# GpSimd's addition of x1 to the output, ordered behind VectorE's activation scales

**Trace summary.** The page is one execution under the profiler, slowest core; times in us unless marked ns, Lnnn a source line. Parts: engine busy times, 40 slices in busy tenths (PEclk is TensorE's granted clock), DMA queues, the critical chain, the costliest instruction groups (busy, mean ns, idle before and its releaser), DMA issues.

```text
span 1444.4 us, 37249 instructions
## 1 busy us (share of the span) xinstructions
PE 1290.8 (89%) x12850; PEld 579.0 (40%) x12850; DVE 1214.2 (84%) x2743; ACT 1138.8 (79%) x1225; POOL 819.2 (57%) x1244
## 2 busy tenths in 40 slices
PE   5889999999999999999999999999999999999863
PEld 3333434444444444344444434444433434444332
DVE  7667988888898888898888889888889988888645
ACT  1788888888888888888888888888888888888831
POOL 5134655665655566565556566555656555665446
PEclk9899999999999999999999999999999999999975
DMA  5555556556655555655555565565556455556430
GB/s 182 163 177 177 154 169 189 172 155 199 189 150 184 174 167 167 205 170 161 181 182 161 175 206 153 164 190 177 154 192 199 143 181 183 167 161 190 117 76 31
DMA packets 174560, 241.48 MB, mean 167 GB/s; under 512 B 28336, under 2 KB 145200, under 8 KB 174512
## 3 DMA queue, kind: packets, MB, share of 16 engines
q1 hardware_dynamic: 140176, 206.78, 46.5%
q10 hardware_dynamic: 34336, 34.08, 7.6%
HBM read 154.80 MB, written 69.21 MB: 155 GB/s over the span
## 4 chain that ended last, share of the span: by engine, by line
PE 33%; DVE 30%; POOL 17%; issue 12%; ACT 3%; DMA 2%; SPq 2%; DVEq 1%; POOLq 0%; ACTq 0%
PE heads_ps L761 10%; PE scores_ps L748 6%; DVE diagonal L1340 5%; POOL xn L1086 5%; PE misc_ps L677 5%; POOL y_sb L1094 4%; DVE xscale L1304 4%; POOL ln_rstd L1068 4%; DVE x L1274 3%; PE misc_ps L633 3%; DVE v_sb L1225 3%; DVE ln_stats L1181 3%; PE misc_ps L604 2%; ACT probs L966 2%; DVE weighted L1248 2%
## 5 line engine op out<-in xcount | busy, mean ns | idle before, releaser
L966 ACT ACTIVATE probs<-scores_ps 128x1024 f32<-128x1024 f32 x768 | 766.8, 1028 | 121.0 <-PE scores_ps L748 118.1
L761 PE MATMUL heads_ps<-probs,v_sb 128*32 128x512 f32 x4096 | 518.7, 601 | 2.7 <-DVE heads L1237 2.0
L748 PE MATMUL scores_ps<-q_rep,k_rep 64*128 64x128 f16 (+2 forms) x5120 | 340.7, 252 | 72.1 <-DVE diagonal L1340 39.9
L1340 DVE TENSOR_TENSOR diagonal<-scores_ps,comp 128x1024 f32<-128x1024 f32 x256 | 311.6, 1217 | 82.6 <-PE scores_ps L748 82.2
L748 PEld LDWEIGHTS scores_ps<-q_rep,k_rep 64*128 64x128 f16 x5120 | 158.2, 94 | 398.1 <-ACT probs L966 177.2
L973 ACT ACTIVATE probs<-diagonal 128x2048 f32<-128x2048 f32 x128 | 246.2, 1923 | 0.0
L1103 POOL TENSOR_TENSOR q_hl<-weighted,q_hl 128x768 f16<-128x768 f32 x64 | 116.6, 1822 | 206.0 <-DVE q_hl L1255 206.0
L1061 POOL TENSOR_TENSOR ln_neg_mean<-zero,ln_moments 128x4 f32<-128x4 f32 (+1 forms) x131 | 26.5, 202 | 301.5 <-DVE ln_moments L1189 301.3
L761 PEld LDWEIGHTS heads_ps<-probs,v_sb 128*32 128x32 f32 x4096 | 94.4, 108 | 163.6 <-issue 160.9
L1237 DVE COPY heads<-heads_ps 128x512 f32<-128x512 f32 x128 | 87.7, 685 | 66.5 <-PE heads_ps L761 66.5
L1248 DVE SCALAR_TENSOR_TENSOR weighted<-misc_ps,edges 128x384 f32<-128x384 f32 x256 | 129.3, 547 | 6.8 <-PE misc_ps L633 6.3
(11 more groups left out here) (150 smaller groups left out, 1605.4 us busy)
## 6 DMA issues: line engine op xcount, KB each, us to landing
q_rep<-q_scratch SPq DMA_DIRECT2D x128, 384.0 KB, 4.1
k_rep<-k_scratch SPq DMA_DIRECT2D x256, 192.0 KB, 4.1
q_scratch<-q_hl SPq DMA_DIRECT2D x64, 384.0 KB, 2.6
k_scratch<-k_hl SPq DMA_DIRECT2D x64, 384.0 KB, 4.3
x_in<-in_L_attn_x_dram ACTq DMA_DIRECT2D x32, 512.0 KB, 3.7
heads_c<-heads SPq DMA_DIRECT2D x256, 64.0 KB, 2.3
den_spread<-den_scratch SPq DMA_DIRECT2D x256, 64.0 KB, 2.6
x_res<-in_L_attn_x_dram ACTq DMA_DIRECT2D x32, 512.0 KB, 4.7
```

Source lines behind the costliest of these rows:

```text
L748: ins = mm(scores_ps[:, place + par, at:at + n * P], k_rep[rows, pair, kv_, k_cols], q_rep[rows, pair, qv_, q_cols], start=True, stop=True)
L761: ins = mm(heads_ps[W32 * g:W32 * (g + 1), :], v_sb[:, b.slot, kt, at:at + W32], probs[:, quad % 2, g, kt, :], start=(kt == 0), stop=(kt = ...
L966: nc.scalar.activation(flat[:, :, at:at + S], scores_ps[:, place:place + 2, :], ACT.Exp, scale=EXP_SCALE).then_inc(off_probs, 1)
L1340: v.tensor_tensor(diagonal[:, quad % 2, 2 * two:2 * two + 2, :], scores_ps[:, place:place + 2, :], comp[:].rearrange("p t n -> p (t n)").u ...
```

**Timings so far.**

| | before |
|---|---|
| median of 3 runs | 1447.17 us (1446.94 to 1452.58) |
| the profiled execution's own time | 1446.26 us |
| its span | 1444.4 us |
| mean granted TensorE clock | 0.979 |
| TensorE matmuls busy | 1290.8 us (89%) |
| VectorE busy | 1214.2 us (84%) |
| ScalarE busy | 1138.8 us (79%) |
| GpSimd busy | 819.2 us (57%) |

**Computes.**

```python
def attn(x):                                   # x: [32, 512, 256]
    latent = (x @ Wk + x @ Wv) @ W_down_kv
    q, k, v = heads(x @ Wq), heads(latent @ W_up_k), heads(latent @ W_up_v)
    scores = clip(q @ k.T / 16) * decay        # decay: exp(-0.0001 * |i - j|)
    return softmax(clip(scores)) @ v @ Wo

def ffn(x):
    xh = x @ Hadamard
    scale = clip(max(abs(xh), -1), 1e-5) / 7   # one per token
    xq = clip(round(xh / scale), -8, 7) * scale
    return xq @ ternary(weight).T

x1  = x  + layernorm(attn(layernorm(x)))
out = x1 + layernorm(ffn(layernorm(x1)))
```

**Modification.** In the loop's iterations `add_out` waits for `square_ready` of batch i-2 before the addition. `square_ready` is raised by the last instruction of `act_scales`. In the closing steps after the loop, `add_out` is as before.

```diff
-            def add_out(b):
+            def add_out(b, scales_first=False):
                 m = ln[4]
                 pool.wait_ge(ln_ready[4], b.done)
...
                 ins.then_inc(ffn_normed, 1)
                 pool.wait_ge(ffn_normed, b.done)
+                if scales_first:
+                    pool.wait_ge(square_ready, b.other(1).done)
                 nc.gpsimd.tensor_tensor(out_sb[:, b.rows], out_sb[:, b.rows], x1[:, b.slot, b.rows], ALU.add).then_inc(out_ready, 1)
...
                     if present[group]:
-                        steps[name](b.other(DISTANCE_OF[group]), *part)
+                        steps[name](b.other(DISTANCE_OF[group]), *part, **({"scales_first": True} if name == "add_out" else {}))
```

**Effect.** Run time went down by 2.3%.

The changed kernel takes 1415.88 us (median of 4 runs, 1414.45 to 1418.34) against 1448.63 us of the kernel before (4 runs, 1446.94 to 1452.58). The ratio is 0.977, with a 95% interval of 0.975 to 0.980, so it is 2.3% faster.

What follows compares the result with a forecast made beforehand. The prediction took TensorE, back to back at nearly full clock, as the bound. 29 stops of 1.29 us give 37 us, less 4 given back: 1447 less about 33 is 1414 us, range 1403 to 1430.

Steps and rivals of the forecast that it cites:

- xscale is held, not working: VectorE's 128x4 multiplication takes 2.23 us because GpSimd's addition to out_sb holds it up; apart, it should take about 0.17 us.
- The diagonal product is not held by the addition it now overlaps: VectorE's diagonal product reads PSUM, so overlapping GpSimd's moved addition should leave it at 1.22 us.
- TensorE gets back only its own stop: Before the score matmuls: 1.29 us regained in each of 29 iterations, 37 us, though VectorE regains 2.06 us each.
- The stop is due to the diagonal product: TensorE's 39.9 us idle before the score matmuls was put down to VectorE's diagonal product ending 2 us late.
- About 4 us are given back in TensorE's wait for the normalized heads: Wo matmuls, coming earlier, wait a few tenths for heads_c where its DMA lands later; 4 us taken off the gain.
- The way to no gain: TensorE, 1.3 us early, waits for heads_c each iteration, paced by the denominators' DMA; about 1450 us, chance of same time 0.06.
- The feared delay by the later addition: Within the no-gain case, GpSimd's later addition delays the denominators' DMA chain to heads_c by a further 0.1 us.

**Why the prediction was right.**

The main cause is shown: in the kernel before, VectorE's xscale instruction was held up by GpSimd's addition, 2.23 us instead of 0.17, in 28 of the loop's iterations. The two results behind it, VectorE's diagonal product and ScalarE's xscale_inv, came some 2 us late, and TensorE's score matmuls stood still some 1.3 us for them each time. The change keeps the two instructions apart, and TensorE's wait for the diagonal product fell from 39.9 to 3.9 us. The forecast was 1414 us in a range of 1403 to 1430; 1415.88 was measured.

- **xscale is held, not working.** Right. After the change its median is 170 ns. It is also 170 ns when only the addition is moved behind the heads' normalization, without any new wait (1415.41 us, ratio 0.977). With the addition left in place and the diagonal product put ahead of xscale, xscale began 1.65 us after the addition, took 0.76 us and ended 0.04 us behind it. This is what the Trainium skill states on the page "SBUF — State Buffer", in "Who interferes with whom": VectorE and GpSimd share a port pair, whichever starts first keeps it for its whole instruction, and a `tensor_scalar` is among the VectorE operations that can ask for it. The traces agree with that, with the 2.23, 0.76 and 0.17 us above.
- **The diagonal product is not held by the addition it now overlaps.** Right: 1.22 us before and after. The same section says that a VectorE instruction with at most one SBUF input, outside the modes that take both ports, does not contend; the product has one input in PSUM, and the 1.22 us agree.
- **TensorE gets back only its own stop, 29 times 1.29 or 37 us, not the 2.06 us that VectorE gets back each time.** Right in size. The xscale group on VectorE fell from 65.3 to 7.5 us, which is 57.8 us or 28 times 2.06; TensorE's wait for the diagonal product fell by 36.0, or 28 times 1.29. The count of 29 was one too many: in the last of these iterations xscale took 0.17 us in the kernel before too, as the addition had ended ahead of it.
- **The stop is due to the diagonal product.** Incomplete; this step was read from one row. The profile puts TensorE's wait down to the product, which came last. With the product made ahead of xscale and all else as before, the kernel took 1448.58 us (ratio 1.000): the wait moved to ScalarE's softmax unit (31.7 to 69.5 us), which stood behind its wait for xscale_inv. With the product made late again in the changed kernel, by an unused instruction of 2.15 us ahead of it, the kernel took 1447.01 us. Either late result costs the whole gain. The forecast came out because the change hastens both, which the prediction did not say; in this step it was luck.
- **About 4 us are given back in TensorE's wait for the normalized heads.** Right in kind, low in size: the wait rose from 1.8 to 9.3 us, 7.5 in all, and came 18 times, 0.5 us each on average. As forecast, the DMA of the denominators sets it: with the addition moved behind the heads' normalization the wait was still 8.4 us. Some 3.6 us less in the other waits and in matmul time, which the prediction did not have in its sum, make up for the difference, so the closeness of 1414 to 1415.88 is in part luck.
- **The way to no gain, that TensorE waits for heads_c in each iteration instead.** It happened in part, and ate a fifth (7.5 of 36.0 us). The feared delay by the later addition did not show: 31 of the 33 heads_c instructions still start behind the DMA, with 34.9 us of GpSimd idle time in front of them.

**What to carry to other kernels.**

A VectorE instruction of a few elements that takes microseconds, and ends just when a GpSimd instruction does, is, as here with 2.23 us instead of 0.17, waiting and not working; separate the two by an order that the kernel can afford, and ask first what stands behind the short one. When a hold delays several results, a list of waits names only the one that came last: before mending that one alone, look how late the others are, since here mending one of two gained nothing. Move only the instruction that collides, as moving its neighbour too (the normalization that frees a buffer) made the kernel 16% slower than before.

**What the runs showed of the hardware.**

The hold goes both ways, and the order of starts decides. The kernel before has a pair that starts almost together in 28 iterations: VectorE's cast of 128x768 elements and a GpSimd product of 128x4. Two of these iterations:

```profile
681.02 0.20 POOL L1073 TENSOR_TENSOR ln_rstd<-ln_root,xscale 128x4 f32<-128x4 f32 x1
681.03 0.60 DVE L1255 CAST k_hl<-weighted 128x768 f16<-128x768 f32 x1
...
723.45 0.56 DVE L1255 CAST k_hl<-weighted 128x768 f16<-128x768 f32 x1
723.46 0.61 POOL L1073 TENSOR_TENSOR ln_rstd<-ln_root,xscale 128x4 f32<-128x4 f32 x1
```

Over the run, the product takes 0.60 to 0.61 us and the cast 0.56 in the 17 iterations where the cast starts first. In the other 11, the product takes 0.20 us and the cast 0.59 to 0.61. So 0.01 us in the order of starts decides which of the two is held.

A long GpSimd instruction is held too. In the changed kernel VectorE's quantization starts first:

```profile
723.99 0.69 DVE L1314 TENSOR_SCALAR x_hl<-ffn 128x1024 bf16<-128x1024 f32 x1
```

and GpSimd's subtraction of 128x768 elements 0.16 us later:

```profile
704.69 1.65 POOL L1103 TENSOR_TENSOR q_hl<-weighted,q_hl 128x768 f16<-128x768 f32 x1 [1.47 <-DVE q_hl L1257]
...
724.15 2.04 POOL L1103 TENSOR_TENSOR q_hl<-weighted,q_hl 128x768 f16<-128x768 f32 x1 [3.18 <-DVE q_hl L1257]
```

The second subtraction is 0.39 us longer than the first, which has no such neighbour. It is the same over the whole run: the 29 subtractions beside the quantization take 2.02 to 2.04 us, and the other 35 take 1.64 to 1.65, those before the first quantization among them. The 0.39 us are less than the 0.53 us for which the two overlap, and why is open.

Unexpected was how close the two routes to TensorE lie. In the kernel before, where the diagonal product came last, the stop was 1.31 us; with the product put ahead of xscale, where ScalarE's softmax unit came last, it was 1.32 us:

```profile
734.62 0.72 PE L748 MATMUL scores_ps<-q_rep,k_rep 64*128 64x256 f16 x8 [1.31 <-DVE diagonal L1340]
...
736.03 0.39 PE L748 MATMUL scores_ps<-q_rep,k_rep 64*128 64x128 f16 x4 [1.32 <-ACT probs L966]
```
